# A column that is spread over all partitions by TensorE transposes, or through device memory

## The chip, the cores and the metric

The kernel runs on one core of a Trainium2 chip. The metric is device time in microseconds; for the kernel before, the median of three runs.

## The reference

128 graphs of 128 nodes with 256 features pass through two attention layers. Only the first one's logits touch the change. For each graph, `feat_proj = x @ fc_w.T + fc_b`, and with one weight vector each, `q = feat_proj @ q_w.T + q_b` and `k = feat_proj @ k_w.T + k_b`, so that q and k are one number per node. Then

```
logits = q + swapaxes(k)             # logits[n, m] = q[n] + k[m]
masked = logits + (1 - adj) * -1e9
masked = where(masked >= 0, masked, 0.01 * masked)
atten  = softmax(masked)
x1     = atten @ feat_proj + x
```

The second layer is attention with 8 heads of 32 over x1 (softmax of scores plus log of the clipped adjacency), an output projection, a residual and a layer norm.

## The kernel before, in words

Graphs are taken in groups of four (G = 4), 32 groups (T = 32). Each engine has its own instruction list, written out by hand: an entry (`enter`), `iteration(t)` for t = 6 to 33, and an exit (`leave`). One iteration, here called a round, holds different stages of different groups: the first projection of group t-1, the logits and first attention of group t-2, the Q, K, V projections and first scores of groups t-3 and t-4, the second attention and output of groups t-4 to t-6. A group has two pairs of graphs, so the second attention runs twice a round. Nothing but semaphores ties the engines together, and each engine takes its list strictly in order.

**Where k comes from.** `project_x` (TensorE, L354) multiplies x with fc_w, to which two columns are appended, q and k folded. ScalarE copies the result into `fp` (`copy_fp`, L706, L708), 128 nodes on partitions, 258 values per graph; column 256 is q, column 257 is k. So k lies as a column, one value per partition, and the logits need it as a row, the same on all partitions. `broadcast_k` (L365) makes that: four TensorE transposes (L372), one per graph, of the k column broadcast to 128 columns, into one PSUM bank (`kb`). It is the first thing in an iteration on TensorE, ahead of `project_out` (L488, with L501 and L508), the Q projections (L337), `transpose_shifts` (L436) and `shifted_scores` (L438, with L443 and L449). For groups 0 and 1 the bank is one of the score banks; from group 2 on it is `f_ps[0]`, whose uses in order are listed in `BANK_USES`; `fill` (L340) makes each user wait until the one before has drained.

**What VectorE does with it.** `make_logits` (L1018) waits for the transposes, adds the bias to q (`q_eff`, L1022), and makes four logits (L1026): k of the bank, plus q_eff as a scalar per partition, plus the mask. In `iteration` it stands between `split_shifts` (L1062, L1066 and L1068) and `mean_variance` (L1102, L1106), which is followed by `spread_shiftsT` (L1074), on which `shifted_scores` of the same round waits. After them come `scale_rows` (L1126), the maximum (L1038, L1040) and the leaky relu (L1032), the mask of the next group (L1010), `make_x1T` (L1052), the row maxima (L1059), `lower_OT` (L1087) and `clip_adj` (L1016).

**GpSimd** (POOL) runs `mask_probs` (L1372), `lower_xT` (L1353), `lower_x1T` (L1364), `normalise_atten` (L1358), `apply_gamma` (L1384) and `add_beta` (L1393), all with two inputs in SBUF.

**SyncE** issues all DMAs of the rounds on one queue: `load_adj`, `load_xT`, `store` of one pair, `load_adjT` (L265), `store` of the other pair, each behind a wait.

Of the kernel before, what the change touches and what calls it, by code (L numbers as in the profile page):

```python
# [7 lines left out]
B, N, D = 128, 128, 256  # L8
H = 8
DK = D // H  # L10
P = 128
C = D // P
R = P // DK
G = 4
T = B // G
# [14 lines left out]


BANK_USES = [
    [("kb", 2), ("Q1", 4), ("fp0", 1), ("fp1", 1), ("fp3", 1), ("AG0", 2), ("K1", 3)],
    [("Q0", 4), ("AG1", 3), ("V0", 4), ("fp2", 1), ("ET", 2), ("V1", 4), ("K0", 3)],
]
LEADING_USES = [
# [10 lines left out]
    [("Q0", T - 2), ("AG1", T - 1), ("V0", T - 2), ("V1", T - 2), ("K0", T - 1), ("Q0", T - 1), ("V0", T - 1), ("V1", T - 1)],  # L47
]
WHERE = {name: (b, place, lag) for b, uses in enumerate(BANK_USES) for place, (name, lag) in enumerate(uses)}


@dataclass(frozen=True)
# [15 lines left out]
        return 0 <= self.n < T  # L68


def gat_then_attention(nc, xT, adj, adjT, fc_w, fc_wT, vectors, qk_b, wT, row_vectors, out):
    with ExitStack() as ctx:
        def sb(name, *shape):
            return ctx.enter_context(nc.sbuf_tensor(name, [P, *shape], F32))
# [11 lines left out]
        def sem(name):  # L86
            return ctx.enter_context(nc.semaphore(name))
# [21 lines left out]
        xT_in = [sb(f"xT_in{i}", C, G, N) for i in range(3)]  # L109
        xT_parts = [halves_of("xT0", C, G, N), halves_of("xT1", C, G, N)]  # L110
        adj_in, adjT_in = sb("adj_in", G, N), sb("adjT_in", G, N)
        mask, adj_clip = sb("mask", G, N), sb("adj_clip", G, N)
        fp = [sb("fp0", G, D + 2), sb("fp1", G, D + 2)]
        q_eff = sb("q_eff", G)
# [38 lines left out]
        weights_hi, weights_split = sem("weights_hi"), sem("weights_split")  # L153
        xT_loaded = [sem(f"xT_loaded{i}") for i in range(3)]
        adj_loaded, adjT_loaded = sem("adj_loaded"), sem("adjT_loaded")
        filled = {name: sem(f"filled_{name}") for name in WHERE}
        drained = {name: sem(f"drained_{name}") for name in WHERE}
        xT_hi_ready, xT_split = sem("xT_hi_ready"), sem("xT_split")
# [32 lines left out]
        def before(name, k):  # L191

            b, place, lag = WHERE[name]
            if (name, k.n) in LEADING_USES[b]:
                place = LEADING_USES[b].index((name, k.n))
                if place == 0:
                    return None, None
                other, n = LEADING_USES[b][place - 1]
                return other, Group(n)
            t = k.n + lag  # L200
            if (name, k.n) in TRAILING_USES[b]:
                place = TRAILING_USES[b].index((name, k.n))
                if place > 0:
                    other, n = TRAILING_USES[b][place - 1]
                    return other, Group(n)
                t = SLOTS.stop
            while t >= 0:
                place -= 1
                if place < 0:
                    place, t = len(BANK_USES[b]) - 1, t - 1  # L210
                other, other_lag = BANK_USES[b][place]
                if 0 <= t - other_lag < T and not (other == "kb" and t - other_lag < 2):
                    if (other, t - other_lag) in LEADING_USES[b]:
                        break
                    return other, Group(t - other_lag)
            other, n = LEADING_USES[b][-1]
            return other, Group(n)

        def k_bank(u):

            return s_ps[u.n] if u.n < 2 else f_ps[WHERE["kb"][0]]

# [12 lines left out]
        def lives(k, first=0):  # L235

            return first <= k < T
# [14 lines left out]
        @block.sync  # L252
        def _(sp):
            def load_xT(u):

                at_least(sp, drained["AG1"], u.n - 2)
                sp.dma_start(xT_in[u.third][:, :, :, :], xT[u.n]).then_inc(xT_loaded[u.third], 16)

            def load_adj(u):
                at_least(sp, mask_ready, u.n)  # L260
                sp.dma_start(adj_in[:, :, :], adj[u.n]).then_inc(adj_loaded, 16)

            def load_adjT(u):
                at_least(sp, clip_ready, u.n)
                sp.dma_start(adjT_in[:, :, :], adjT[u.n]).then_inc(adjT_loaded, 16)  # L265

            def store(k, p):
                if is_last(k) and p == PAIRS - 1:
                    for s in range(S):
                        sp.wait_ge(last_out[s], 1)  # L270
                        sp.dma_start(out_g[k.n, p][:, s], out_sb[p][:, s, :]).then_inc(out_stored[p], 16)
                    return
                sp.wait_ge(out_ready, nth(k, p) + 1)
                sp.dma_start(out_g[k.n, p], out_sb[p][:, :, :]).then_inc(out_stored[p], 16)

            def enter():
                load_adj(Group(2))
                load_xT(Group(3))
                load_adjT(Group(1))
                load_adj(Group(3))  # L280
                load_xT(Group(4))
                load_adj(Group(4))
                load_xT(Group(5))
                load_adjT(Group(2))
                load_adj(Group(5))
                store(Group(0), 0)

            def leave():
                load_adjT(Group(T - 1))
                store(Group(T - 4), 1)  # L290
                store(Group(T - 3), 0)
                store(Group(T - 3), 1)
                store(Group(T - 2), 0)
                store(Group(T - 2), 1)
                store(Group(T - 1), 0)
                store(Group(T - 1), 1)

            def iteration(t):
                if lives(t, 2):
                    load_adj(Group(t))  # L300
                if lives(t, 3):
                    load_xT(Group(t))
                if lives(t - 6):
                    store(Group(t - 6), 1)
                if lives(t - 3, 1):
                    load_adjT(Group(t - 3))
                if lives(t - 5):
                    store(Group(t - 5), 0)

            for dst, src in FOLDED:  # L310
                sp.dma_start(dst, src, allow_slow_non_contiguous=True).then_inc(folded_loaded, 16)
            load_xT(Group(0))
            sp.dma_start(fcw_in[:, :, :], fc_wT.rearrange("(c p) n -> p c n", p=P)).then_inc(fcw_loaded, 16)
            load_xT(Group(1))
            load_adj(Group(0))
            sp.dma_start(qkb[:, :], qk_b.partition_broadcast(P), allow_slow_non_contiguous=True).then_inc(qkb_loaded, 16)
            for dst, src in WEIGHTS:
                sp.dma_start(dst, src).then_inc(weights_loaded, 16)
            load_adjT(Group(0))
            load_adj(Group(1))  # L320
            load_xT(Group(2))
            enter()
            for t in SLOTS:
                iteration(t)
            leave()
            for p in range(PAIRS):
                sp.wait_ge(out_stored[p], 16 * (T + p))

        @block.tensor
        def _(pe):  # L330
# [34 lines left out]
            def broadcast_k(u):  # L365

                bank = k_bank(u)
                if u.n >= 2:
                    fill("kb", u)
                pe.wait_ge(drained["fp3"], u.n + 1)  # L370
                for g in range(G):
                    last = tr(bank[:, g * N:(g + 1) * N], fp[u.parity][:, g, D + 1:D + 2].to_broadcast([P, P]), ident[:, :])  # L372
                has_filled(last, "kb")
# [226 lines left out]
                project_out(Group(T - 1), 1)  # L600

            def iteration(t):
                if lives(t - 2, 2):
                    broadcast_k(Group(t - 2))
                if lives(t - 6):
                    project_out(Group(t - 6), 1)
                if lives(t - 4):
# [389 lines left out]
        def _(dve):  # L997
# [15 lines left out]
            def clip_adj(k):  # L1013
                at_least(dve, probs_ready, R * nth(k, 0))
                dve.wait_ge(adjT_loaded, 16 * (k.n + 1))
                v.tensor_scalar(adj_clip[:, :, :], adjT_in[:, :, :], CLIP, None, ALU.max).then_inc(clip_ready, 1)  # L1016

            def make_logits(u):  # L1018

                bank = k_bank(u)  # L1020
                dve.wait_ge(filled["kb"], u.n + 1)
                v.tensor_scalar(q_eff[:, :], fp[u.parity][:, :, D], logit_bias[:, 0:1], None, ALU.add).then_inc(q_eff_ready, 1)  # L1022
                dve.wait_ge(mask_ready, u.n + 1)
                dve.wait_ge(q_eff_ready, u.n + 1)
                for g in range(G):
                    last = v.scalar_tensor_tensor(logit[:, g, :], bank[:, g * N:(g + 1) * N],  # L1026
                                                  q_eff[:, g:g + 1], mask[:, g, :], ALU.add, ALU.add)
                has_drained(last, "kb")

# [100 lines left out]
            def enter():  # L1130
# [43 lines left out]
                make_mask(Group(4))  # L1174
                row_max(Group(1), 1, 3)
                lower_OT(Group(0), 1)
                make_x1T(Group(3), 0)

            def leave():
# [60 lines left out]
            def iteration(t):  # L1240
# [36 lines left out]
                    scale_rows(Group(t - 5), 0)  # L1277
                if lives(t - 4):
                    clip_adj(Group(t - 4))
                if lives(t - 2, 1):  # L1280
                    make_x1T(Group(t - 2), 0)
                if lives(t - 5):
# [257 lines left out]
```

## Time and profile before

| | us |
|---|---|
| three runs | 911.51, 911.65, 913.74 |
| the profiled execution, its own time | 914.68 |
| its span | 912.8 |

| engine | busy us | share of the span |
|---|---|---|
| PE | 888.0 | 97% |
| DVE | 693.8 | 76% |
| ACT | 610.4 | 67% |
| POOL | 685.9 | 75% |

PE is TensorE, DVE is VectorE, ACT is ScalarE, POOL is GpSimd, SP is SyncE (SPq its DMA queue). The span is the time from the first to the last recorded instruction; the execution's own time is that of the device around it, 1.9 us more here. Busy shares are means over the whole span; whether an engine sets the time is to be read from the chain of waits.

### The profile page before, as it was taken

What the parts mean: (1) busy time and instruction counts of PE and PEld (TensorE: products, weight loads), DVE (VectorE), ACT (ScalarE), POOL (GpSimd) and SP (SyncE); (2) the same over time, 40 slices, a digit from 0 to 9 for tenths busy, and PEclk for the clock granted to TensorE, in tenths of its full rate; (3) what the DMA queues carried; (4) which work ended last, traced back from release to release, by engine and by line L of the source; (5) the groups of instructions that cost most, each with busy time, mean ns of one, the idle gap of its engine ahead of it and who ended that gap; (6) DMA issues with size and microseconds to landing.
All of it is one profiled execution on the core that took longest, in us unless ns stands there. A gap on an engine that the chain in (4) does not pass through costs nothing.

```text
span 912.8 us, 33393 instructions
## 1 busy us (share of the span) xinstructions
PE 888.0 (97%) x14246; PEld 799.9 (88%) x14246; DVE 693.8 (76%) x1397; ACT 610.4 (67%) x1321; POOL 685.9 (75%) x546
## 2 busy tenths in 40 slices
PE   8899999999999999999999999999999999999976
PEld 7788999989999898999998899999899999887865
DVE  4568778878777867877787787788787778777676
ACT  4565777666677676677766667777667776765543
POOL 2367877787977778887778888777879777777764
PEclk9999999999999999999999999999999999999998
DMA  5102222121222121121212122121112221111011
GB/s 196 48 25 71 71 60 61 59 59 49 71 72 60 51 69 48 60 72 60 71 49 71 44 64 71 60 61 58 53 55 72 71 60 49 37 37 36 25 37 35
DMA packets 33410, 54.31 MB, mean 59 GB/s; under 512 B 2928, under 2 KB 20848, under 8 KB 33264
## 3 DMA queue, kind: packets, MB, share of 16 engines
q1 hardware_dynamic: 33264, 52.19, 18.5%
q8 instruction: 113, 1.85, 0.8%
q14 instruction: 33, 0.27, 0.1%
HBM read 35.40 MB, written 16.78 MB: 57 GB/s over the span
## 4 chain that ended last, share of the span: by engine, by line
PE 91%; DVE 4%; ACT 2%; issue 1%; POOL 1%; DMA 0%; SPq 0%; DVEq 0%; ACTq 0%
PE f_ps L337 39%; PE a_ps L508 9%; PE s_ps L430 7%; PE a_ps L476 7%; PE s_ps L449 6%; PE f_ps L389 6%; PE o_ps L484 6%; PE s_ps L443 3%; PE a_ps L501 3%; PE f_ps L379 1%; PE f_ps L372 1%; DVE neg_max L1059 1%; PE s_ps L436 1%; ACT probs L758 1%; DVE OT_lo L1087 1%
## 5 line engine op out<-in xcount | busy, mean ns | idle before, releaser
L1372 POOL TENSOR_TENSOR probs<-probs,adj_clip 128x512 f32<-128x512 f32 x252 | 335.2, 1347 | 98.6 <-ACT probs L758 98.3
L1059 DVE TENSOR_REDUCE neg_max<-s_ps 128x4 f32<-128x512 f32 x256 | 163.6, 679 | 3.2 <-PE s_ps L430 3.2
L1052 DVE SCALAR_TENSOR_TENSOR x1T<-f_ps,cols,xT_in 128x512 f32<-128x512 f32 x64 | 48.1, 751 | 149.9 <-PE f_ps L389 149.5
L758 ACT ACTIVATE probs<-s_ps 128x512 f32<-128x512 f32 x256 | 132.6, 603 | 30.4 <-PE s_ps L449 27.4
L1384 POOL TENSOR_TENSOR out_gamma<-scaled,rows 128x512 f32<-128x512 f32 x63 | 84.4, 1340 | 27.4 <-DVE scaled L1126 27.4
L1087 DVE TENSOR_TENSOR OT_lo<-OT,OT_hi 128x512 fp32r<-128x512 f32 x64 | 87.8, 1372 | 2.0 <-ACT OT_hi L737 2.0
L1364 POOL TENSOR_TENSOR x1T_lo<-x1T,x1T_hi 128x512 fp32r<-128x512 f32 x62 | 78.0, 1277 | 12.6 <-ACT x1T_hi L726 12.6
L1358 POOL TENSOR_TENSOR atten<-exp,rinv 128x512 f32<-128x512 f32 x32 | 33.4, 1042 | 70.3 <-DVE rinv L1045 70.3
L1393 POOL TENSOR_TENSOR out_sb<-out_gamma,rows 128x512 f32<-128x512 f32 x63 | 82.4, 1307 | 0.2
L772 ACT ACTIVATE log_var<-mean_var,eps_col 128x2 f32<-128x2 f32 x64 | 19.0, 297 | 94.1 <-DVE mean_var L1106 93.2
L1353 POOL TENSOR_TENSOR xT_lo<-xT_in,xT_hi 128x512 fp32r<-128x512 f32 x62 | 79.2, 1297 | 3.7 <-ACT xT_hi L704 3.7
L337 PE MATMUL f_ps<-fcw_hi,xT_hi 128*128 128x258 f32 x256 | 79.9, 312 | 1.4 <-ACT fp L708 1.0
L508 PE MATMUL a_ps<-wo_hi,OT_hi 128*128 128x256 f32 x252 | 76.0, 302 | 3.2 <-DVE OT_lo L1087 3.2
L337 PE MATMUL f_ps<-wv_hi,x1T_hi 128*128 128x256 f32 x256 | 76.1, 297 | 1.3 <-DVE x1T_lo L1295 1.3
L430 PE MATMUL s_ps<-KT,QT 32*128 32x128 f32 x2048 | 75.1, 283 | 1.4 <-ACT probs L758 1.2
L747 ACT ACTIVATE KT<-f_ps,cols 128x512 f32<-128x512 f32 x64 | 44.1, 689 | 47.4 <-PE f_ps L337 47.4
L430 PEld LDWEIGHTS s_ps<-KT,QT 32*128 32x128 f32 x2048 | 63.0, 186 | 14.0 <-issue 13.6
L337 PE MATMUL f_ps<-fcw_lo,xT_hi 128*128 128x258 f32 x256 | 73.6, 287 | 0.0
L337 PE MATMUL f_ps<-fcw_hi,xT_lo 128*128 128x258 f32 x256 | 73.6, 287 | 0.0
L337 PE MATMUL f_ps<-wv_lo,x1T_hi 128*128 128x256 f32 x256 | 72.4, 283 | 0.0
L337 PE MATMUL f_ps<-wv_hi,x1T_lo 128*128 128x256 f32 x256 | 72.3, 282 | 0.0
L476 PE MATMUL a_ps<-probs,ones 128*32 128x128 f32 x2048 | 70.8, 280 | 0.4 <-POOL probs L1372 0.3
(131 smaller groups left out, 2634.2 us busy)
## 6 DMA issues: line engine op xcount, KB each, us to landing
xT_in<-in_xT SPq DMA_DIRECT2D x32, 512.0 KB, 3.6
out<-out_sb SPq DMA_DIRECT2D x63, 256.0 KB, 2.2
adj_in<-in_adj SPq DMA_DIRECT2D x32, 256.0 KB, 2.8
adjT_in<-in_adjT SPq DMA_DIRECT2D x32, 256.0 KB, 3.3
w_in<-in_wT SPq DMA_DIRECT2D x1, 1024.0 KB, 8.3
fcw_nat<-in_fc_w SPq DMA_DIRECT2D x1, 256.0 KB, 2.9
fcw_in<-in_fc_wT SPq DMA_DIRECT2D x1, 256.0 KB, 4.6
rows<-in_row_vectors SPq DMA_DIRECT2D x1, 256.0 KB, 9.7
```

What stands on the lines that cost most here:

```text
L337: last = mm(psum, a, b, start=(n == 0), stop=(n == len(steps) - 1))
L430: last = mm(s_ps[r][:, j * N:(j + 1) * N], QT[k.parity][q, o, S * p + s, :], KT[k.parity][q, o, S * p + s, :], start=True, stop=True)
L476: last = mm(a_ps[r * DK:(r + 1) * DK, n], ones[:, :], probs[p][:, r, s, o, :], start=True, stop=True)
L508: last = mm(y_ps[:, s * D:(s + 1) * D], x, w, start=False, stop=(s == S - 1 and n == len(steps) - 1))
L758: fn(probs[p][:, r, :, :, :], s_ps[r][:, :], ACT.Exp).then_inc(exp_ready, 1)
L1059: v.tensor_reduce(neg_max[:, r, :], s_ps[r][:, :].rearrange("p (j n) -> p j n", j=S * C), AX_X, ALU.max, negate=True).then_inc(max_ready, 1)
L1087: v.tensor_tensor(OT_parts[1][:, :, :, :], OT[:, :, :, :], OT_parts[0][:, :, :, :].bitcast(F32), ALU.subtract).then_inc(OT_split, 1)
L1353: g_.tensor_tensor(xT_parts[u.parity][1][:, c, :, :], xT_in[u.third][:, c, :, :], xT_parts[u.parity][0][:, c, :, :].bitcast(F32), ALU.subt ...
L1364: g_.tensor_tensor(x1T_parts[k.parity][1][:, c, :, :], x1T[k.parity][:, c, :, :], x1T_parts[k.parity][0][:, c, :, :].bitcast(F32), ALU.sub ...
L1372: g_.tensor_tensor(probs[p][:, r, :, :, :], probs[p][:, r, :, :, :], adj_clip[:, S * p:S * (p + 1), :].unsqueeze(2).to_broadcast([P, S, C, ...
L1384: g_.tensor_tensor(out_gamma[:, :, :], scaled[:, :, :], gamma_row[:, :].unsqueeze(1).to_broadcast([P, S, D]), ALU.mult).then_inc(gamma_rea ...
L1393: g_.tensor_tensor(out_sb[p][:, :, :], out_gamma[:, :, :], beta_row[:, :].unsqueeze(1).to_broadcast([P, S, D]), ALU.add).then_inc(out_read ...
```

## The change

From group 4 on, the four transposes are gone. VectorE transposes the k columns of the four graphs in 32x32 blocks (`turn_k`), behind `clip_adj` in the iteration before the one in which the logits are made. The input is the four columns repeated to 32, so that the first four rows of each block of 32 partitions hold 32 nodes of the four graphs. SyncE writes them with four DMAs of 4 rows of 128 bytes to a row per graph in device memory (`keep_k`), waits for these, and reads the 2 KB back to all 128 partitions in one DMA of 256 KB (`spread_k`), between `load_adjT` and the second `store`. `make_logits` then reads k from SBUF (`k_rows`) instead of PSUM. The bank's list loses `kb`; groups 0 to 3 stay as they were. With t the iteration, `turn_k(t-1)` feeds `make_logits(t-1)` of iteration t+1.

```diff
 BANK_USES = [
-    [("kb", 2), ("Q1", 4), ("fp0", 1), ("fp1", 1), ("fp3", 1), ("AG0", 2), ("K1", 3)],
+    [("Q1", 4), ("fp0", 1), ("fp1", 1), ("fp3", 1), ("AG0", 2), ("K1", 3)],
...
+WHERE["kb"] = (0, None, None)
+SPREAD_FROM = 4
...
+            def keep_k(u):
+
+                sp.wait_ge(k_ready, u.n - SPREAD_FROM + 1)
+                at_least(sp, k_spread, 16 * (u.n - SPREAD_FROM))
+                for r in range(R):
+                    q = slice(r * DK, (r + 1) * DK)
+                    sp.dma_start(k_kept_rows[:, q], k_turned[r * DK:r * DK + G, :]).then_inc(k_kept, 16)
+
+            def spread_k(u):
+
+                sp.wait_ge(k_kept, 16 * R * (u.n - SPREAD_FROM + 1))
+                sp.wait_ge(drained["kb"], u.n)
+                sp.dma_start(k_rows[:, :, :], k_kept_rows.partition_broadcast(P)).then_inc(k_spread, 16)
...
                 if lives(t - 3, 1):
                     load_adjT(Group(t - 3))
+                if lives(t - 1, 2):
+                    keep_k(Group(t - 1))
+                    spread_k(Group(t - 1))
                 if lives(t - 5):
                     store(Group(t - 5), 0)
...
             def iteration(t):
-                if lives(t - 2, 2):
-                    broadcast_k(Group(t - 2))
                 if lives(t - 6):
                     project_out(Group(t - 6), 1)
...
+            def turn_k(u):
+
+                for g in range(G):
+                    dve.wait_ge(drained[f"fp{g}"], u.n + 1)
+                at_least(dve, k_kept, 16 * R * (u.n - SPREAD_FROM))
+                v.transpose(k_turned[:, :].rearrange("p (e g) -> p e g", g=G),
+                            fp[u.parity][:, :, D + 1:D + 2].rearrange("p g o -> p o g").to_broadcast([P, DK // G, G])).then_inc(k_ready, 1)
+
             def make_logits(u):
 
-                bank = k_bank(u)
-                dve.wait_ge(filled["kb"], u.n + 1)
+                if u.n < SPREAD_FROM:
+                    k_of = k_bank(u)[:, :].rearrange("p (g n) -> p g n", g=G)
+                    dve.wait_ge(filled["kb"], u.n + 1)
+                else:
+                    k_of = k_rows
+                    dve.wait_ge(k_spread, 16 * (u.n - SPREAD_FROM + 1))
                 v.tensor_scalar(q_eff[:, :], fp[u.parity][:, :, D], logit_bias[:, 0:1], None, ALU.add).then_inc(q_eff_ready, 1)
                 dve.wait_ge(mask_ready, u.n + 1)
                 dve.wait_ge(q_eff_ready, u.n + 1)
                 for g in range(G):
-                    last = v.scalar_tensor_tensor(logit[:, g, :], bank[:, g * N:(g + 1) * N],
+                    last = v.scalar_tensor_tensor(logit[:, g, :], k_of[:, g, :],
                                                   q_eff[:, g:g + 1], mask[:, g, :], ALU.add, ALU.add)
                 has_drained(last, "kb")
...
                 if lives(t - 4):
                     clip_adj(Group(t - 4))
+                if lives(t - 1, 2):
+                    turn_k(Group(t - 1))
                 if lives(t - 2, 1):
                     make_x1T(Group(t - 2), 0)
...
+    k_kept_rows = nc.dram_tensor("k_kept_rows", (G, N), F32, kind="Internal").ap()
```

The same pair of calls for group 4 stands at the ends of SyncE's and VectorE's `enter`.

## Rows read from the trace of the kernel before

**Rows 1.** The page: span, busy us of the engines, the chain by engine.

```profile
span 912.8 us, 33393 instructions
...
PE 888.0 (97%) x14246; PEld 799.9 (88%) x14246; DVE 693.8 (76%) x1397; ACT 610.4 (67%) x1321; POOL 685.9 (75%) x546
...
PE 91%; DVE 4%; ACT 2%; issue 1%; POOL 1%; DMA 0%; SPq 0%; DVEq 0%; ACTq 0%
```

**Rows 2.** The chain in order of time, 380 to 440: start, us, what.

```profile
381.36 0.44 PE f_ps L372 x4
...
408.24 0.44 PE f_ps L372 x4
```

**Rows 3.** DVE timeline, 403 to 436: start, us, engine, line, operation [idle before].

```profile
408.51 0.33 DVE L1068 TENSOR_TENSOR shifts<-neg_max,shifts 128x16 fp32r<-128x16 f32 x1
408.77 1.32 DVE L1022 TENSOR_SCALAR q_eff<-fp,logit_bias 128x4 f32<-128x4 f32 x1
410.19 1.12 DVE L1026 SCALAR_TENSOR_TENSOR logit<-f_ps,q_eff,mask 128x128 f32<-128x128 f32 x4
...
412.25 0.66 DVE L1074 TENSOR_TENSOR shiftsT<-s_ps,select_col 128x512 fp32r<-128x512 f32 x1
...
426.19 0.42 DVE L1016 TENSOR_SCALAR adj_clip<-adjT_in 128x512 f32<-128x512 f32 x1
429.68 0.75 DVE L1052 SCALAR_TENSOR_TENSOR x1T<-f_ps,cols,xT_in 128x512 f32<-128x512 f32 x1 [3.08 <-PE f_ps L389]
```

**Rows 4.** Timelines of PE and DVE around the shifted scores, 413 and 827.

```profile
413.34 0.51 PE L443 MATMUL s_ps<-shiftsT,ones_r 32*128 32x512 f32 x4
...
827.55 0.66 DVE L1074 TENSOR_TENSOR shiftsT<-s_ps,select_col 128x512 fp32r<-128x512 f32 x1
...
828.26 0.51 PE L443 MATMUL s_ps<-shiftsT,ones_r 32*128 32x512 f32 x4 [0.83 <-DVE shiftsT L1074]
```

**Rows 5.** The transposes' line L372: ns min/median/max, first and last start.

```profile
L372 PE MATMUL f_ps<-ident,fp x120: 270/272/273, 49.7 to 811.4; 128*128 128x128 f32 x120
```

**Rows 6.** SP's timeline, and the DMA issues with us to landing.

```profile
426.64 0.33 SPq L265 DMA_DIRECT2D adjT_in<-in_adjT  x1
...
adj_in<-in_adj SPq DMA_DIRECT2D x32, 256.0 KB, 2.8
...
rows<-in_row_vectors SPq DMA_DIRECT2D x1, 256.0 KB, 9.7
...
cols<-in_vectors SPq DMA_DIRECT2D x1, 7.0 KB, 1.7
```

**Rows 7.** Timelines of DVE and POOL: one operation beside POOL and without it.

```profile
31.90 1.07 DVE L1040 SCALAR_TENSOR_TENSOR neg_leaky_max<-neg_max 128x4 f32<-128x4 f32 x1
...
414.56 0.16 DVE L1040 SCALAR_TENSOR_TENSOR neg_leaky_max<-neg_max 128x4 f32<-128x4 f32 x1
...
30.40 2.56 POOL L1353 TENSOR_TENSOR xT_lo<-xT_in,xT_hi 128x512 fp32r<-128x512 f32 x2 [1.17 <-ACT xT_hi L704]
```

**Rows 8.** The tile logit: ns min/median/max of what writes and reads it.

```profile
L1026 DVE SCALAR_TENSOR_TENSOR logit<-f_ps,q_eff,mask x120: 340/344/354, 50.9 to 814.0; 128x128 f32<-128x128 f32 x120
...
L1032 DVE SCALAR_TENSOR_TENSOR leaky<-logit x32: 679/684/1252, 19.5 to 817.7; 128x512 f32<-128x512 f32 x32
```

**Rows 9.** POOL timeline, 403 to 436.

```profile
405.83 4.23 POOL L1372 TENSOR_TENSOR probs<-probs,adj_clip 128x512 f32<-128x512 f32 x3
410.02 2.55 POOL L1353 TENSOR_TENSOR xT_lo<-xT_in,xT_hi 128x512 fp32r<-128x512 f32 x2
415.56 1.29 POOL L1372 TENSOR_TENSOR probs<-probs,adj_clip 128x512 f32<-128x512 f32 x1 [3.00 <-ACT probs L758]
```

**Rows 10.** A PE gap near the end; then windows: busy us of engines, granted clock (PEclk), DMA.

```profile
880.63 0.51 PE L443 MATMUL s_ps<-shiftsT,ones_r 32*128 32x512 f32 x4 [1.27 <-DVE shiftsT L1074]
...
829.00:832.00 3.00, 3.00 (x60) 2.64 (x60) 0.56 (x2) 1.66 (x4) 2.73 (x4) 0.50 0.47 124
880.00:883.00 3.00, 2.37 (x76) 2.21 (x80) 1.91 (x5) 1.89 (x5) 1.49 (x2) 1.00 0.03 5
```

More of the change, by code:

```diff
@@ L68, in exists, with gat_then_attention @@
         return 0 <= self.n < T
-def gat_then_attention(nc, xT, adj, adjT, fc_w, fc_wT, vectors, qk_b, wT, row_vectors, out):
+def gat_then_attention(nc, xT, adj, adjT, fc_w, fc_wT, vectors, qk_b, wT, row_vectors, k_kept_rows, out):
     with ExitStack() as ctx:
@@ L111, in gat_then_attention @@
         adj_in, adjT_in = sb("adj_in", G, N), sb("adjT_in", G, N)
+        k_turned, k_rows = sb("k_turned", DK), sb("k_rows", G, N)
         mask, adj_clip = sb("mask", G, N), sb("adj_clip", G, N)
@@ L155, in gat_then_attention @@
         adj_loaded, adjT_loaded = sem("adj_loaded"), sem("adjT_loaded")
+        k_ready, k_kept, k_spread = sem("k_ready"), sem("k_kept"), sem("k_spread")
         filled = {name: sem(f"filled_{name}") for name in WHERE}
@@ L211, in before @@
                 other, other_lag = BANK_USES[b][place]
-                if 0 <= t - other_lag < T and not (other == "kb" and t - other_lag < 2):
+                if 0 <= t - other_lag < T:
                     if (other, t - other_lag) in LEADING_USES[b]:
@@ L285, in enter @@
                 load_adj(Group(5))
+                keep_k(Group(4))
+                spread_k(Group(4))
                 store(Group(0), 0)
@@ L1176, in enter @@
                 lower_OT(Group(0), 1)
+                turn_k(Group(4))
                 make_x1T(Group(3), 0)
@@ L1536 @@
     out = nc.dram_tensor("out", (B, N, D), F32, kind="ExternalOutput").ap()
-    gat_then_attention(nc, *args, out)
+    k_kept_rows = nc.dram_tensor("k_kept_rows", (G, N), F32, kind="Internal").ap()
+    gat_then_attention(nc, *args, k_kept_rows, out)
     r = run_bass_kernel_spmd(nc, [arrays], core_ids=[0])
```

## The prediction

> **What bounds the kernel now.** I read the page first: PE is busy 888.0 of 912.8 us and makes up 91% of the chain that ended last [rows 1]. Then the chain in order of time, to see how a round repeats and what the transposes occupy in it: the four at L372 take 0.44 us and come back after 26.88 us (381.36 to 408.24), with other PE work directly on both sides [rows 2]. A round is therefore PE's own work, 26.87 us, and each microsecond taken from PE is a microsecond of the round, if nothing else becomes late. Last the timelines of DVE and POOL around the place where the logits are made, because the change moves an operand of theirs from PSUM to SBUF. What the reader is to see there: DVE makes the logits between two things that PE waits for. The order on DVE is shifts L1068, q_eff L1022, four logits L1026, the statistics L1102, then shiftsT L1074, which ends at 412.91 [rows 3]; PE's shifted scores L443, which need it, start at 413.34 [rows 4]. When PE truly waits for it, it starts 0.05 us behind the end of shiftsT (827.55 + 0.66 = 828.21, start 828.26 [rows 4]). So DVE has 413.34 - 412.96 = 0.38 us to spare in a round of 26.87 us. Everything that makes the logits later by more comes out on PE.
>
> **Removed.** Iterations 6 to 33 lose broadcast_k, 28 times four transposes; they are 112 of the 120 in [rows 5] (272 ns each, overlapped, 0.44 us for four [rows 2]). 28 x 0.44 = 12.3 us of PE time, all of it on the chain. PE's next work, project_out, was waiting only for PE, and Q1's bank is now free once K1 is drained instead of when the logits are done; both are early. With PE 0.44 earlier at L443 it would start at 412.90, so the spare 0.38 us of DVE is gone too.
>
> **Added on DVE, turn_k.** One transpose of 128x32, behind adj_clip (ends 426.61) and ahead of x1T (429.68, which waited 3.08 us for PE) [rows 3]. The trace has no such transpose; between nothing and the 0.66 us of shiftsT, a whole 128x512, it fits into that idle time. I take 0.2 us, on no path. If the idle time were gone it would delay x1T, which the next ACT copy and POOL's subtraction wait for. Should it need the port that POOL holds (below), it would end up to 1.3 us later, still before 429.68.
>
> **Added on SP.** keep_k waits for that transpose, behind load_adjT, issued at 426.64 for 0.33 us. Four issues at 0.33 to 0.6 us (0.4 taken) end at about 428.6; a small copy lands in 1.7 us (cols), so 430.3. Then the broadcast, one issue of 0.4 us and a landing. By adj_in, which is also 256 KB in rows of 2 KB to 128 partitions, 2.8 us; by rows, the only broadcast of that size, 9.7 us, but that one was queued behind 1 MB at the start. I take 2.8, as both are 256 KB and this one has the queue to itself: 433.5 [rows 6]. q_eff, ahead of which DVE now waits for it, starts at 435.6 (408.77 + 26.87) [rows 3]: 2.1 us to spare, cost nothing. Its ends: nothing, and 9.7 - 2.8 - 2.1 = 4.8 us a round. Queued behind these waits on SP are the store of the other pair (due when POOL ends out_sb, about 432.7, after SP is free again) and the loads of the next iteration, all later. The Trainium skill, SBUF — State Buffer, section on the DMA setup-cost knee, fits a transfer as about 2 us plus its bytes over 436 GB/s; by it the broadcast would be 2.6 us, an estimate, and the sum the same.
>
> **Moved: the logits read SBUF twice.** Before, L1026 had k in PSUM and the mask in SBUF; now both are in SBUF. This is the step that decides. At 31.90 a tiny L1040 (same operation, 128x4, both inputs in SBUF) took 1.07 us where it takes 0.16 at 414.56, and ended when the POOL instructions that began at 30.40 ended [rows 7]. leaky L1032, both inputs in SBUF, is 684 ns at the median and 1252 at the most, while L1026 with its PSUM input never left 340 to 354 ns in 120 times [rows 8], though POOL was busy beside it in the round shown [rows 3, 9]. So a two-input operation with both in SBUF waits until POOL's running instruction ends. [Rows 3, 9] also show who comes next: POOL runs three probs from 405.83 to 410.06; L1068 ends at 408.84, about where the second of them does (410.06 less one of 1.28), q_eff is at the door at 408.77, and still it ends only at 410.09, with the third. DVE and POOL alternate, even when DVE's next instruction stands ready.
>
> Price of it: q_eff ends at 410.09 and POOL starts the first of two xT_lo at 410.02, 1.28 us each [rows 9]. Logit 1 waits until 411.3 and ends about 411.5. Then POOL's second xT_lo to 412.7. Logit 2, 3, 4 follow at 0.2 us each (an all-SBUF 128x512 is 0.68 against 0.75 for x1T with PSUM, so 0.07 off the present spacing of 0.26) and end at 413.3, since POOL is idle until 415.56 [rows 9]. Before, they ended at 411.31. That is 2.0 us later, hence shiftsT at 414.9 and L443 at 414.95 against 413.34: the round grows by 1.6 us, the 0.44 us gained being already used up in PE's wait of 2.05 us. The ends of this cost: 0.35 us a round if DVE keeps the port for all four once it has it (logits done at 412.05), and a gain if there is no wait at all. I take 1.6, because the row that is nearest, q_eff behind L1068 in the same place, shows the alternation. POOL still has the two xT_lo at that place because its work up to there starts behind scaled, which moves with PE; the collision therefore doesn't wander off.
>
> The Trainium skill, SBUF — State Buffer, section SBUF: two separate sides, says that a DVE operation with two SBUF inputs and a GpSimd operation exclude each other for a whole instruction, whichever starts first. It speaks against this change, and the trace agrees (the 1.07 us at 31.90). [...]
>
> **The clock.** PE's new gap of 2.05 us may let its clock fall. Behind a gap of 0.83 us and others shortly before, the granted clock was 0.50 for 3 us (1.2 instead of 2.4 GHz); behind one of 1.27 us it stayed at 1.00 [rows 4, 10]. A fall costs 1.5 us. Ends: none of 27 rounds, and all, 40 us. I take a third, 9 rounds, 13.5 us; an estimate between the two, as the rows show one of each.
>
> **Sum.** 27 rounds have xT_lo (iterations 6 to 32): 27 x 1.6 = 43.2 us; the 28th only gains 0.4. 42.8 + 13.5 = 56.3 us. The profiled execution took 914.68 us with a span of 912.8, 3 us above the median of 911.65; I set the sum on the median: 968 us.
>
> **Rivals.**
> - DVE keeps the port for all four logits: 27 x 0.35 = 9.5 us, gaps of 0.8 us, no falls of the clock: 921 us. For it: they have no wait between them and overlap in the pipeline. Against: L1068 and q_eff overlap too. 0.10.
> - No wait, a clean gain (the other side): PE runs through, L443 at 412.90. Mechanism: k is read like a PSUM operand, or POOL gives way. It decides if the four logits end no later than now, at 411.3: then all of 0.44 x 28 = 12.3 us comes off, 899 us. For it: PE is the bound and nothing else is late. Against: [rows 7, 8]. 0.12.
> - The broadcast is late: lands as rows did, 4.8 us behind q_eff's place; most of it goes to PE, 27 x (4.8 + what is left of the port's wait, 1.0) = 155 us, 1070 us. Against: nothing else is in the queue. 0.04.
> - Gain and loss cancel: a port wait in some rounds only, 911 us. 0.02.
> - That the change does not do what it says: the transposes of groups 0 to 3 stay, so 16 of 128 remain; already counted.
>
> **How the numbers follow.** Forecast 0.72, at 954 (no fall) to 995 us (a fall each round). A measurement can tell 0.3%, 2.7 us, from no change. Faster 0.12; the same 0.02; slower 0.72 + 0.10 + 0.04 = 0.86. The range takes in the forecast but for its last few microseconds, and the keeping rival: 920 to 990 us. The gain and the late broadcast are left out, 0.16.
>
> **What would show it.** In the changed profile: a round of about 28.5 us from L443 to L443, longer where the clock fell; the first two logits of a round at over 1 us instead of 0.34, each ending with one of POOL's xT_lo, and the last two at about 0.25; PE idle some 2 us ahead of L443 with shiftsT as its releaser; no wait of q_eff for the broadcast; the four copies landed some 5 us ahead of it; turn_k at 0.2 us in DVE's idle time; falls of the clock in some rounds. I am wrong on the decisive step if the logits stay at 0.25 to 0.35 us beside a busy POOL; wrong on the alternation if only the first is long; wrong on the path of k if q_eff is released by the broadcast.

## The result

The changed kernel takes 983.64 us (median of four runs, 982.34 to 985.81) where the kernel before took 912.69 us (911.51 to 915.77): a ratio of 1.0776, with a 95% interval of 1.0758 to 1.0794. The prediction was 968 us in a range of 920 to 990 us, so the result lies near the upper end of the range.

The page of the changed kernel, to be read against [rows 1]. Its lines L1059 and L1055 are the logits and q_eff (L1026 and L1022 before), L466 the shifted scores (L443 before), L1107 shiftsT.

```profile
span 982.8 us, 33420 instructions
...
PE 902.4 (92%) x14134; PEld 808.2 (82%) x14134; DVE 761.2 (77%) x1425; ACT 606.4 (62%) x1321; POOL 691.1 (70%) x546
...
PE 60%; DVE 34%; issue 3%; ACT 1%; DMA 1%; POOL 1%; DVEq 0%; SPq 0%; ACTq 0%
...
L1059 DVE SCALAR_TENSOR_TENSOR logit<-k_rows,q_eff,mask 128x128 f32<-128x128 f32 x112 | 90.1, 862 | 2.9
```

PE was 91% of the chain and is 60%; DVE was 4% and is 34%. PE has 112 instructions fewer and is busy 14 us longer, as part of its work ran at half the clock. A logit takes 862 ns on average, where it took 344. The tile's own view gives the spread (min/median/max), and it is no longer a constant, as it was in [rows 8]:

```profile
L1059 DVE SCALAR_TENSOR_TENSOR logit<-k_rows,q_eff,mask x112: 337/1268/1380, 89.4 to 883.9; 128x128 f32<-128x128 f32 x112
```

One round, from the timelines of DVE, POOL and PE, to be read against [rows 3, 4, 9]. The second logit row is from a window that ends behind the second logit, so it holds two of the four.

```profile
440.27 1.33 DVE L1055 TENSOR_SCALAR q_eff<-fp,logit_bias 128x4 f32<-128x4 f32 x1
441.70 3.09 DVE L1059 SCALAR_TENSOR_TENSOR logit<-k_rows,q_eff,mask 128x128 f32<-128x128 f32 x4
...
441.70 2.57 DVE L1059 SCALAR_TENSOR_TENSOR logit<-k_rows,q_eff,mask 128x128 f32<-128x128 f32 x2
...
445.73 0.66 DVE L1107 TENSOR_TENSOR shiftsT<-s_ps,select_col 128x512 fp32r<-128x512 f32 x1
...
441.53 1.29 POOL L1389 TENSOR_TENSOR xT_lo<-xT_in,xT_hi 128x512 fp32r<-128x512 f32 x1
...
442.78 1.34 POOL L1389 TENSOR_TENSOR xT_lo<-xT_in,xT_hi 128x512 fp32r<-128x512 f32 x1
...
446.44 0.51 PE L466 MATMUL s_ps<-shiftsT,ones_r 32*128 32x512 f32 x4 [1.94 <-DVE shiftsT L1107]
```

The first two logits take 2.57 us and end at 444.27, behind POOL's second xT_lo (444.12); the last two add 0.52 us. q_eff ended at 441.60, so the logits end 3.19 us behind it; before it was 1.22. shiftsT follows 2 us later than it would, and PE waits 1.94 us for it. This kind of round, with two logits waiting, is the more frequent; in 7 of the 26 rounds in which logits and POOL collide, three logits wait. Over the span PE waited 58.2 us there in 31 times; before it was 3.9 us in 4.

**Rounds.** From one second-pair L466 to the next there are 26 periods between 92.15 and 859.28 us, and they are of two kinds: nine of 28.38 to 28.53 us and seventeen of 30.04 to 30.14 us; before, they were 26.87 us, but for one of 27.03. Three neighbours in a row, and the windows behind two of them (busy us of PE, PEld, DVE, ACT, POOL, then the granted clock, DMA share and GB/s):

```profile
446.44 0.51 PE L466 MATMUL s_ps<-shiftsT,ones_r 32*128 32x512 f32 x4 [1.94 <-DVE shiftsT L1107]
...
476.58 0.51 PE L466 MATMUL s_ps<-shiftsT,ones_r 32*128 32x512 f32 x4 [1.96 <-DVE shiftsT L1107]
...
504.97 0.50 PE L466 MATMUL s_ps<-shiftsT,ones_r 32*128 32x512 f32 x4 [1.89 <-DVE shiftsT L1107]
...
447.00:450.00 3.00, 3.00 (x76) 2.88 (x72) 2.97 (x5) 2.62 (x6) 1.34 (x2) 0.65 0.00 0
450.00:453.00 3.00, 3.00 (x88) 2.80 (x83) 0.89 (x2) 1.87 (x6) 3.00 (x3) 0.78 0.38 93
...
477.00:480.00 3.00, 3.00 (x112) 2.88 (x108) 2.96 (x6) 2.62 (x7) 1.21 (x1) 1.00 0.03 5
```

Behind 446.44 the clock fell (0.65 and 0.78 on average of two windows, so some 3.4 us at 1.2 GHz), and the next L466 came 30.14 us later. Behind 476.58, after a gap of the same length, it stayed, and the next came after 28.39 us. So a fall costs 1.69 us, the difference of the two kinds.

**The way of k** (from the timelines of SP and DVE, and the DMA issues), to be read against [rows 6]:

```profile
461.27 0.23 DVE L1044 STREAM_TRANSPOSE k_turned<-fp 128x32 f32<-128x32 f32 x1
...
461.81 1.31 SPq L277 DMA_DIRECT2D k_kept_rows<-k_turned  x4
464.53 0.34 SPq L283 DMA_DIRECT2D k_rows<-k_kept_rows  x1
...
k_rows<-k_kept_rows SPq DMA_DIRECT2D x28, 256.0 KB, 3.1
...
470.38 1.34 DVE L1055 TENSOR_SCALAR q_eff<-fp,logit_bias 128x4 f32<-128x4 f32 x1
```

The transpose takes 0.23 us in DVE's idle time. The four copies are issued in 1.31 us and landed 1.4 us behind the last issue (the broadcast starts at 464.53). The broadcast lands 3.1 us after its issue, at 467.6, and q_eff wants it at 470.38: 2.8 us to spare. Only in the first round did q_eff wait for it:

```profile
DVE q_eff L1055 <- DMA k_rows<-k_kept_rows: 3.7, 1, 3.7
```

**Where the 70 us of span went** (982.8 - 912.8): 26 rounds at 1.52 us more, 39.5; seventeen falls of the clock at 1.69, 28.7; the first round, 1.4 (L466 at 92.15, L443 before at 90.74). That is 69.6.

### The profile page after: what moved, and what is told of

Its sections match the earlier page's. It is cut to its first block, busy times and chain, and to the rows that moved or that the text cites. A ratio compares the mean times of both kernels' runs of the same rounds, so it can differ in the third digit from the quotient of the medians.

```text
span 982.8 us, 33420 instructions
## 1 busy us (share of the span) xinstructions
PE 902.4 (92%) x14134; PEld 808.2 (82%) x14134; DVE 761.2 (77%) x1425; ACT 606.4 (62%) x1321; POOL 691.1 (70%) x546
## 4 chain that ended last, share of the span: by engine, by line
PE 60%; DVE 34%; issue 3%; ACT 1%; DMA 1%; POOL 1%; DVEq 0%; SPq 0%; ACTq 0%
PE f_ps L360 17%; DVE logit L1059 9%; PE a_ps L499 8%; DVE neg_max L1092 7%; PE o_ps L507 6%; PE s_ps L472 6%; PE f_ps L412 6%; PE a_ps L531 5%; DVE OT_lo L1120 4%; PE s_ps L453 4%; DVE q_eff L1055 3%; PE s_ps L466 3%; DVE stats L1135 2%; DVE OT L1115 2%; DVE shiftsT L1107 2%
## 5 line engine op out<-in xcount | busy, mean ns | idle before, releaser
L1420 POOL TENSOR_TENSOR out_gamma<-scaled,rows 128x512 f32<-128x512 f32 x63 | 86.5, 1373 | 33.0 <-DVE scaled L1159 33.0
L1059 DVE SCALAR_TENSOR_TENSOR logit<-k_rows,q_eff,mask 128x128 f32<-128x128 f32 x112 | 90.1, 862 | 2.9
L466 PE MATMUL s_ps<-shiftsT,ones_r 32*128 32x512 f32 x256 | 32.4, 496 | 58.3 <-DVE shiftsT L1107 58.2
L499 PE MATMUL a_ps<-probs,ones 128*32 128x128 f32 x2048 | 84.2, 315 | 0.4 <-POOL probs L1408 0.2
L1120 DVE TENSOR_TENSOR OT_lo<-OT,OT_hi 128x512 fp32r<-128x512 f32 x64 | 76.4, 1194 | 2.0 <-ACT OT_hi L758 2.0
L507 PE MATMUL o_ps<-probs,V 128*32 128x128 f32 x2048 | 77.5, 298 | 0.0
L758 ACT ACTIVATE OT_hi<-OT 128x512 fp32r<-128x512 f32 x64 | 40.4, 632 | 57.8 <-DVE OT L1115 54.7
L466 PEld LDWEIGHTS s_ps<-shiftsT,ones_r 32*128 32x128 f32 x256 | 12.2, 181 | 77.6 <-DVE shiftsT L1107 76.5
```

What stands on the lines that cost most here:

```text
L499: last = mm(a_ps[r * DK:(r + 1) * DK, n], ones[:, :], probs[p][:, r, s, o, :], start=True, stop=True)
L507: last = mm(o_ps[r * DK:(r + 1) * DK, n], V[:, S * p + s, f0:f0 + DK], probs[p][:, r, s, o, :], start=True, stop=True)
L1059: last = v.scalar_tensor_tensor(logit[:, g, :], k_of[:, g, :], q_eff[:, g:g + 1], mask[:, g, :], ALU.add, ALU.add)
L1120: v.tensor_tensor(OT_parts[1][:, :, :, :], OT[:, :, :, :], OT_parts[0][:, :, :, :].bitcast(F32), ALU.subtract).then_inc(OT_split, 1)
L1420: g_.tensor_tensor(out_gamma[:, :, :], scaled[:, :, :], gamma_row[:, :].unsqueeze(1).to_broadcast([P, S, D]), ALU.mult).then_inc(gamma_rea ...
```

## The experiments

Seven kernels, each timed against the kernel before on the same chip.

**One SBUF input less for the logits.** In the first, ScalarE puts k into the PSUM bank, and `make_logits` reads it there, so that a logit has one SBUF input again. The bank is back in its place in `BANK_USES`.

```diff
+            def bank_k(u):
+                act.wait_ge(k_spread, 16 * (u.n - SPREAD_FROM + 1))
+                other, group = before("kb", u)
+                act.wait_ge(drained[other], group.n + 1)
+                fn(k_bank(u)[:, :], k_rows[:, :, :], ACT.Copy).then_inc(filled["kb"], 1)
...
+                if lives(t - 1, 2):
+                    bank_k(Group(t - 1))
                 if lives(t, 2):
                     upper_xT(Group(t))
```

> The changed kernel with one thing put back: ScalarE copies the broadcast k (128x512, about 0.6 us) from SBUF to the PSUM bank that the transposes used, and the logits read it there. Theory (the loss is the logits' wait for POOL, because both inputs lie in SBUF): logits at 0.34 us each again, four in about 1.13 us, no PE gap ahead of the shifted scores, and the 28 x 0.44 us of the transposes come off: 899 to 904 us. Rival A (the way through device memory is late or disturbs other DMAs): stays above 950 us. Rival B (taking the transposes away gains nothing, as something else is late next): 912 us.

910.19 us, ratio 0.9953 (0.9933 to 0.9972). 73 us of the changed kernel's loss are gone, so rival A falls, and all of the loss hangs on where the logits read k. The forecast of 899 to 904 us was missed by 6 us, and the time alone lies nearer to rival B's 912 us. The rounds decide against rival B, as they are shorter than before; the profile shows what took the rest of the gain (DVE timeline):

```profile
437.49 0.40 DVE L1064 TENSOR_SCALAR q_eff<-fp,logit_bias 128x4 f32<-128x4 f32 x1 [0.86 <-ACT f_ps L726]
438.00 1.13 DVE L1068 SCALAR_TENSOR_TENSOR logit<-f_ps,q_eff,mask 128x128 f32<-128x128 f32 x4
```

The logits are at 1.13 us for four again, but q_eff waits 0.86 us for the copy, which stands behind the K copies on ScalarE, and PE's Q1 waits for the bank (9.4 us in 26 times ahead of its weight loads). Behind the first, the rounds are 26.55 to 26.70 us, where the transposes' 0.44 us off 26.87 would make 26.43. The start cost more as well: the first L465 of the rounds is at 93.97 us, 3.2 behind the kernel before.

**The port's wait alone**, on the kernel before: transposes stay, there is no DMA and no turn, only the logits' k comes from an SBUF tile that holds something else.

```diff
-                    last = v.scalar_tensor_tensor(logit[:, g, :], bank[:, g * N:(g + 1) * N],
+                    k_of = bank[:, g * N:(g + 1) * N] if u.n < 4 else fcw_nat[:, 0, 0:N]
+                    last = v.scalar_tensor_tensor(logit[:, g, :], k_of,
```

> The kernel before, transposes on TensorE and no extra DMA or DVE transpose; only the logits of groups 4 and up read an SBUF tile (a constant one) in the place of k's bank, so these logits leave k out. Theory: the same two waits for POOL, the L443 start is set by DVE, so the 0.44 us of transposes lie in PE's gap: 28.4 us a round where the clock holds, gap of 1.5 us instead of 1.94, 952 to 984 us, by how often the clock falls. Rival (the DMA way or the turn costs the time): 912 us.

954.49 us, ratio 1.0448 (1.0430 to 1.0467). Its rounds are 28.34 to 28.65 us, most of them 28.36 or 28.37, and the changed kernel's rounds without a fall are 28.38 at the least: the way through device memory adds nothing to a round, and the transposes, still there, do not make it longer either. They are made up for by a shorter wait of PE. Where this wait lies I had wrong: it is at Q1, whose bank the logits must free, not ahead of the shifted scores (PE timeline):

```profile
433.92 0.50 PE L337 MATMUL f_ps<-x1T_hi,wq_hi 128*128 128x512 f32 x1 [1.22 <-DVE logit L1027]
```

The gap is 1.22 us, and the granted clock was 0.996 on average. The number of waits was wrong too: in most of its rounds three logits wait, not two.

**POOL out of the way.** The changed kernel, with one wait more.

```diff
                 if lives(t - 1, 2):
+                    pool.wait_ge(drained["kb"], t - 1)
                     lower_xT(Group(t - 1), 0)
```

> The changed kernel, with POOL's first lower_xT of each round made to wait until the logits are done; POOL has 3 us idle behind it. Theory: logits all short (0.2 to 0.3 us each), done at or before the old place, PE's gap gone: 899 to 903 us. Rival A (the SBUF operand is slow by itself, without POOL): above 950 us. Rival B (POOL's 1 us delay is passed on to PE's projection of the next group): 905 to 930 us.

904.13 us, ratio 0.9899 (0.9876 to 0.9922), between the forecast and rival B's 905 us. The length of its rounds, below, decides against that rival. The operand in SBUF is not slow by itself; it is slow beside POOL. With two xT_lo moved by one microsecond the change turns from 71 us lost into 9 us gained. POOL, DVE and PE of a round (POOL's and DVE's timelines; the chain in order of time):

```profile
428.42 4.25 POOL L1408 TENSOR_TENSOR probs<-probs,adj_clip 128x512 f32<-128x512 f32 x3
433.69 2.53 POOL L1389 TENSOR_TENSOR xT_lo<-xT_in,xT_hi 128x512 fp32r<-128x512 f32 x2 [1.02 <-DVE logit L1059]
...
431.54 2.06 DVE L1059 SCALAR_TENSOR_TENSOR logit<-k_rows,q_eff,mask 128x128 f32<-128x128 f32 x4
...
434.20 1.40 PE f_ps L360 x6
435.60 0.44 PE s_ps L466 x3
```

The expectation that all logits are short was wrong: the first still waits for POOL's third probs, which ends at 432.67, and the four take 2.06 us. But nothing of POOL comes between the others, they are done at 433.60, and PE runs from Q1 into the shifted scores. 21 of 27 rounds are 26.43 us, 0.44 less than before: all of what the transposes took. The first is 26.57, the other five 26.50 to 26.58.

**One logit instruction in the place of four.** The changed kernel, with k plus mask in one tensor_tensor; these logits leave q out. The instruction that makes q_eff stands ahead of the added lines and stays, so it still takes its own turn (1.33 us), other than the expectation says.

```diff
+                if u.n >= SPREAD_FROM:
+                    has_drained(v.tensor_tensor(logit[:, :, :], k_rows[:, :, :], mask[:, :, :], ALU.add), "kb")
+                    return
                 for g in range(G):
```

> The changed kernel with the four logit instructions replaced by one tensor_tensor 128x512 of k and mask, both in SBUF; q and the q_eff instruction are left out. Theory of turns (each DVE instruction with two SBUF inputs waits for one POOL instruction): one wait instead of q_eff's and two of the logits'; DVE ends this step at the latest with the first xT_lo's end plus 0.6 us, 1.4 us earlier than in the changed kernel, and PE's gap is 0.5 us or less: 900 to 925 us. Rival (the port is lost once for the whole stretch, whatever the number of instructions; POOL goes first until it is idle): the wait lasts until both xT_lo are done, gap over 1 us, 945 us or more.

915.60 us, ratio 1.0019 (1.0004 to 1.0034). Turns it is: the instruction waits for one POOL instruction, in the round shown until the first xT_lo ends, and POOL's second runs behind it (DVE and POOL timelines).

```profile
438.82 1.66 DVE L1059 TENSOR_TENSOR logit<-k_rows,mask 128x512 f32<-128x512 f32 x1
...
438.65 2.97 POOL L1392 TENSOR_TENSOR xT_lo<-xT_in,xT_hi 128x512 fp32r<-128x512 f32 x2
```

POOL's pair takes 2.97 us where it takes 2.55 undisturbed [rows 9], as it lets the DVE instruction through between its two. PE's gap is 0.50 to 0.59 us in the rounds that have one, and a round is 26.43 to 27.17 us behind the first. In one piece the operation waits once; cut in four, it waited two or three times in the changed kernel.

**The clock.** The changed kernel, with idle matmuls in PE's gap.

```diff
+                if p == 1 and 0 < k.n < T - 3:
+                    keep_busy(6, s_ps[3])
                 pe.wait_ge(shiftsT_ready, nth(k, p) + 1)
```

> The changed kernel with six idle 128x128 matmuls put on TensorE just ahead of the second pair's shifted scores of a round, into the gap of 1.94 us (about 1.3 us of work, into a bank whose scores have been read). The logits' wait stays. Theory (what is above 28.4 us in a round is the clock that falls behind the gap): no falls, every round 28.4 us, granted clock 0.99 or more: 950 to 958 us. Rival (the rounds of 30.07 us have another cause, as a second wait for POOL): no change, 980 to 986 us.

957.30 us, ratio 1.0487 (1.0462 to 1.0512). 25 of its rounds in a row are 28.38 to 28.40 us, with 0.52 to 0.56 us of gap left; there is none near 30 any more, but for one of 30.08 at the start. The wait on DVE's side is the same, so what the changed kernel loses beyond 957 us is the clock: 26 us for the sixteen falls that are gone.

Here the number of the logits' waits could be seen to vary without changing the end (DVE timeline): DVE arrives one POOL instruction earlier, and the four take 4.15 us.

```profile
426.77 1.32 DVE L1057 TENSOR_SCALAR q_eff<-fp,logit_bias 128x4 f32<-128x4 f32 x1
428.20 4.15 DVE L1061 SCALAR_TENSOR_TENSOR logit<-k_rows,q_eff,mask 128x128 f32<-128x128 f32 x4
```

From there three logits wait, for the third probs and both xT_lo. Seven of the changed kernel's nine short rounds look the same. What fixes the end is POOL's last instruction in that stretch, not how many turns were taken before it.

**A control**, POOL's wait in the kernel before.

```diff
+                    pool.wait_ge(drained["kb"], t - 1)
                     lower_xT(Group(t - 1), 0)
```

> A control: the kernel before, transposes and all, with only POOL's first lower_xT of a round made to wait until the logits are done. Theory (that wait has no worth of its own; the gain of the changed kernel with it is the transposes): no change, 911 to 915 us. Rival (POOL's order alone gives the gain): 900 to 906 us.

912.00 us, ratio 1.0010 (0.9985 to 1.0035), rounds of 26.87 us. That is the median of ten runs, of which nine took 911.40 to 914.69 us and one 923.10. The gain with it in the changed kernel is the transposes'.

**The first round.** POOL's wait, and `SPREAD_FROM = 5`, with group 4's transposes kept in iteration 6.

```diff
-SPREAD_FROM = 4
+SPREAD_FROM = 5
...
             def iteration(t):
+                if t - 2 == 4:
+                    broadcast_k(Group(4))
```

> The changed kernel with POOL's wait, and the way through device memory used from group 5 on instead of 4, so that the first round with it does not wait 3.7 us for a broadcast that was issued late; group 4 keeps its four transposes. Theory: the wait of q_eff for the DMA in the first round cost about 2.7 us of PE and is gone, rounds of 26.43 us as before: 900 to 902 us. Rival (the first round's time has other causes, as the start-up's own waits): 904 us, as with POOL's wait alone.

902.91 us, ratio 0.9896 (0.9877 to 0.9915), a microsecond above the forecast. The wait for the DMA is gone, but the first L464 of the rounds is at 90.90 us, where it was at 91.64 with group 4's k read back: 0.7 us, not 2.7. The other delays of the start took most of that wait in. The result can't be told from the 904.13 us of POOL's wait alone (ratios 0.9896 and 0.9899); both beat the kernel before by 1%, and they are the best versions measured here.

## Why the prediction was right, and where it was off

- **PE bounds the kernel, 0.44 us of it for the transposes.** Shown: with POOL out of the way a round is 26.43 us, 0.44 below 26.87, and POOL's wait by itself gives nothing (912.00 us).
- **The logits, with both inputs in SBUF, wait for POOL.** Shown three ways: alone on the kernel before (954.49 us), and by its end when k is in PSUM (910.19) or POOL waits (904.13).
- **Turns between DVE and POOL.** The forecast was two waits and logits done 3.2 us behind q_eff; measured 3.19 to 3.21 us in the rounds of that kind, 19 of 26. One instruction in the place of four had one wait. That three logits wait in the other seven, and in most rounds of the kernel before with the SBUF read, was not foreseen, and made no difference to the end. The rival that DVE keeps the port for all four (921 us) is out.
- **Growth of the round.** 1.6 us forecast, 1.52 measured without a fall (28.39 against 26.87); PE's gap 2.05 forecast, 1.94 measured. It was 26 rounds and not 27: in the first, the logits came so late that POOL's two xT_lo were done.
- **The way of k** costs nothing in a round, with 2.8 us to spare (2.1 forecast); landing 3.1 us (2.8 taken), the transpose 0.23 us (0.2 taken). The late broadcast came true in one round only, the first, which the prediction did not single out; the first round came 1.4 us later than before.
- **The clock is the term that was mis-sized.** "I take a third, 9 rounds, 13.5 us": it fell in 17 of 26 rounds, at 1.69 us instead of 1.5, 28.7 us. That is 15 us too little. The measured time lies 15.6 us above the predicted 968, but that the two agree is in part luck: the growth of the rounds came to 39.5 us instead of 43.2, the first round cost 1.4 us that the sum did not have, and the sum was set on the median of the runs before, 3 us below the profiled one. Both factors could have been read better from the trace before. It has a third gap of more than 0.8 us ahead of L443, of 1.48 us and with a fall behind it, so that two of three had one, and all three were shorter than the gap that was forecast. And the 1.5 us are half of a 3 us window that ended before its fall did, as the window from 831 shows (PE timeline; windows, columns as in [rows 10]):

```profile
892.04 0.50 PE L443 MATMUL s_ps<-shiftsT,ones_r 32*128 32x512 f32 x4 [1.48 <-DVE shiftsT L1074]
...
831.00:834.00 3.00, 3.00 (x92) 2.70 (x84) 0.00 (x0) 2.53 (x5) 3.00 (x3) 0.79 0.34 90
893.00:896.00 3.00, 2.84 (x64) 2.68 (x64) 1.50 (x4) 2.48 (x5) 2.42 (x2) 0.62 0.00 0
```

- **No gain, no cancelling.** The clean gain needed what one added wait of POOL gives; as the change stands, it was not to be had. The 911 us of the cancelling rival also lie outside the range, so what the range leaves out is 0.18, not 0.16.

The Trainium skill, SBUF — State Buffer, section SBUF: two separate sides, states that a VectorE operation with two SBUF inputs and a GpSimd operation that reads SBUF exclude each other for the whole instruction, and the traces here agree: a logit of 0.34 us took 1.27 us beside an xT_lo of 1.29 us.

## What to carry to other kernels

When an operand of a VectorE operation is moved from PSUM to SBUF, look at what its other operand is and at what GpSimd does at that moment; if both are in SBUF, each such instruction takes its turn with GpSimd's. Fewer and larger ones, or a GpSimd list with the idle time put there, can then be worth more than the work that was saved: here the first took back 68 of the 71 us (in logits that leave q out), the second all 71 and 9 more. What a wait costs is read from the room that the waiting engine has before somebody else stands still (0.38 us here), and when it opens a gap on TensorE, the clock can add to the bill (26 us on top of 45 here). Before giving such a change up, try moving the other engine's work by the length of the collision: one wait turned 71 us lost into 9 gained.

## What the runs showed of the hardware that was not expected

- Gaps of 1.88 to 2.03 us on TensorE, once a round, were followed by a fall of its clock in 16 of 26 cases (the seventeenth fall stood behind the first round's gap of 3.68 us). Gaps of 0.52 to 0.56 us, with idle matmuls ahead of them, had none in 25 rounds, and 26 gaps of 1.22 to 1.39 us in the kernel before with the SBUF read had none either. Length alone does not decide: the kernel before had a fall behind its gap of 0.83 us near the end, and the changed kernel with POOL's wait had none behind its own of 0.83 us there, nor behind one of 2.68 us in its first round. What decides was not tested.
- DVE and POOL alternated one for one in all 26 rounds of the changed kernel in which they collide, though its four logits stand in a row without a wait between them. POOL's pair of xT_lo took 2.97 us with one DVE instruction of 512 elements let in between, against 2.55.
- Four DMAs of 512 bytes took 1.31 us to issue on SyncE, and 1.4 us more until the last had landed in device memory.
